# Local attention's length scaling on one Trainium2 core: queries scaled inside the exponential, keys scaled by POOL, and the order of the work laid anew

## The chip, the cores and the metric

The program runs on all 8 cores of one Trainium2 chip. Each core works on 4 of 32 sequences (256 tokens of 128 numbers) and no core waits for another. The metric is the device time of the slowest core, in microseconds (us). Before the change three runs took 489.27, 489.31 and 489.69 us, a median of 489.31 us.

Engines by their short names: PE is the matrix engine (PEld its weight loads), DVE the vector engine, ACT the scalar engine with its activation functions, POOL the GpSimd engine, SP the engine that issues DMAs. Each runs its own instructions in the order written; between engines, and between dependent instructions of one engine, semaphores hold an instruction back.

## The reference

Four stages follow one another for each sequence: a global attention (`attention`, layer 0), a feed-forward network with three hidden products (`network`), a second global attention (`attention`, layer 1), and two layers of a local transformer (`local` and `gated`). The change touches the local attention alone. Of it:

```
h = shift_token(x);  q, k, v = split(h @ wqkv)           # 8 heads of 64
q = l2norm(q) * qs;  k = l2norm(k) * ksc                 # t / clip(norm(t), 1e-12)
q, k = rotary_xpos(q, k)                                 # x * own + rotate_half(x) * other
sim = einsum(q * 8, k) over a window of 2 x 64 keys;  sim = where(mask, -max, sim)
out = softmax(sim) @ v;  x = x + out @ wo
```

## The kernel before

The last part of the program does 8 local batches on each core: m = 0 to 3 are the four sequences in layer 0, m = 4 to 7 the same in layer 1. For each m, three pieces of `LocalAttention` follow one another, and `gated` follows them.

`prep` (9 steps): PE makes the projection in six pieces of 128x512 (`use` 0 to 3 are query and key of token tile 0, query and key of tile 1; two more are the values). For each of the four, ACT squares it (`square`), DVE multiplies it with two rotary tables (`take_qk`, two instructions at L1220), sums the squares by head (L1222) and holds the sum above 1e-24 (the floor, L1226); POOL adds the two rotary halves into `qk` (`add_terms`, two instructions at L1399) and raises the held sum to the power -0.5 (`invert_length`, L1406), which gives `rlength`, one over the length. In steps 7 and 8 DVE multiplies `qk` with `rlength` (`to_unit`, two instructions of 128x512 each, L1235; step 7 does the queries of both tiles, step 8 the keys).

`turns` and `score`: PE transposes the scaled queries and keys (L1078) and ACT copies them out. For each of 4 pairs of heads PE writes mask plus scores into one PSUM region (L1097 to L1110), DVE finds the negated row maximum (`minus_max`, L1255), and ACT takes the exponential of score plus `minus_max` in four 128x128 instructions (L1351). The region is free for the next pair only when the fourth has ended.

`weigh`: PE transposes the probabilities and multiplies them with the values, DVE divides by the sum, PE transposes and multiplies with `wo`.

Nothing is scheduled at run time. Every piece is a generator for each engine, and `ORDERS`, a table of numbers for each engine at L1711, says how many steps of which generator come next. So each engine's instructions lie in a fixed order in which pieces of `attention` layer 1, both local layers and `gated` are mixed.

The lines that the steps below speak of are these two; the rest is in the functions printed under them:

```
pe.wait_ge(self.scaled_qk, 4 * m + 2 * which + 2)                  # turn(): before a transpose of queries or keys
act.wait_ge(self.max_found, PAIRS * m + pair + 1)                  # before the four exponentials
```

## Time and profile before

| what | value |
|---|---|
| median of three runs | 489.31 us |
| the profiled execution | 489.76 us |
| its span on the slowest core, first to last instruction | 487.9 us |
| busy in the span: PE, DVE, ACT, POOL | 390.2, 342.1, 285.1, 185.3 us |
| chain that ended last, by engine | PE 28%, DVE 28%, ACT 7%, issue 7%, DMA 4%, POOL 3% |
| spans of the eight cores | 484.0 to 487.9 us |

Busy time is the union of an engine's instructions, control instructions not counted. The chain is found by going back from the last instruction to what released it, or to the instruction before it on its engine. "Issue" in it is time in which the engine waited for nothing that the profile shows. The clock column (PEclk) is the clock granted to PE as a share of full speed.

### The profile page before, as it was taken

To read this page: it belongs to the slowest core of one execution; us is meant where nothing else is said; L and a number is where in the kernel's file an instruction comes from. 1 tells how busy PE (TensorE), PEld (TensorE's weight loads), DVE (VectorE), ACT (ScalarE), POOL (GpSimd) and SP (SyncE) were. 2 spreads that over 40 slices of the span, in tenths; PEclk is the share of its full clock that TensorE was granted. 3 is DMA by queue.
4 is the path that set the end of the run, shared out by engine and by line. 5 is a ranking of instruction groups with operands and counts; after the bars stand their busy time and mean duration, and the time that the engine had idled before them with its cause. 6 is when DMAs were issued, how large, how long until landed. Compare 5 with 4: busy or idle time off the path is not lost.

```text
span 487.9 us, 10177 instructions; the slowest of 8 cores (484.0 to 487.9 us)
## 1 busy us (share of the span) xinstructions
PE 390.2 (80%) x3624; PEld 264.8 (54%) x3624; DVE 342.1 (70%) x766; ACT 285.1 (58%) x601; POOL 185.3 (38%) x259
## 2 busy tenths in 40 slices
PE   4597877899867997687989789888788998887733
PEld 2233333467744674333436567767666777675522
DVE  5188898563245545678998899899898889756423
ACT  1426665774135324565777587898686878577411
POOL 2886631010011111212474756727481747312010
PEclk9999999899979998759999899999999999989965
DMA  7821130000002012720001251010101010001000
GB/s 210 199 66 43 41 88 6 3 1 1 0 1 69 0 43 53 198 61 19 3 5 24 50 138 34 2 34 2 35 1 34 2 37 1 12 15 44 1 21 12
DMA packets 26708, 19.62 MB, mean 40 GB/s; under 512 B 4225, under 2 KB 23298, under 8 KB 26658
## 3 DMA queue, kind: packets, MB, share of 16 engines
q1 hardware_dynamic: 26658, 18.97, 15.4%
q8 instruction: 30, 0.49, 0.4%
q14 instruction: 20, 0.16, 0.1%
HBM read 8.54 MB, written 0.52 MB: 19 GB/s over the span
## 4 chain that ended last, share of the span: by engine, by line
PE 28%; DVE 28%; ACT 7%; issue 7%; DMA 4%; POOL 3%; SPq 2%; DVEq 0%; POOLq 0%; ACTq 0%
PE psum L70 14%; DVE local_terms L1220 6%; DVE attention_row_max L573 3%; DVE local_length L1222 3%; DMA local_w_qkv<-in_local_w_qkv 2%; ACT local_prob_q L1351 2%; DVE local_minus_max L1255 2%; DVE local_qk L1235 2%; PE psum L1178 2%; PE psum L774 2%; PE psum L452 1%; PE psum L475 1%; SPq L264 1%; DVE gated_whole L1628 1%; ACT gated_gate L1580 1%
## 5 line engine op out<-in xcount | busy, mean ns | idle before, releaser
L573 DVE TENSOR_REDUCE attention_row_max<-psum 128x2 f32<-128x512 f32 x128 | 81.4, 682 | 34.2 <-PE psum L475 33.3
L604 ACT ACTIVATE attention_prob<-psum 128x512 f32<-128x512 f32 x128 | 70.1, 596 | 33.1 <-PE psum L480 32.4
L475 PE MATMUL psum<-attention_k_stack,attention_q_stack 64*128 64x256 bf16 x256 | 47.9, 304 | 22.3 <-DVE attention_row_max L573 15.4
L1406 POOL TENSOR_TENSOR local_rlength<-local_length_held,base_minus_half 128x8 f32<-128x8 f32 x32 | 55.8, 1744 | 0.0
L1399 POOL TENSOR_TENSOR local_qk<-local_terms 128x256 f32<-128x256 f32 x64 | 45.7, 735 | 22.3 <-DVE local_terms L1220 21.9
L70 PE MATMUL psum<-network_hid,network_h_parts 128*128 128x512 f32 x192 | 46.7, 397 | 0.5 <-DVE network_whole L860 0.4
L70 PE MATMUL psum<-local_w_qkv_parts,local_shifted_parts 128*128 128x512 f32 x144 | 45.1, 426 | 2.3 <-DVE local_shifted_parts L75 2.3
L475 PEld LDWEIGHTS psum<-attention_k_stack,attention_q_stack 64*128 64x128 bf16 x256 | 16.0, 99 | 56.4 <-DVE attention_row_max L573 35.1
L1351 ACT ACTIVATE local_prob_q<-psum,local_minus_max 128x128 f32<-128x128 f32 x128 | 36.6, 370 | 14.1 <-DVE local_minus_max L1255 13.7
L480 PE MATMUL psum<-attention_q_stack,attention_k_stack 64*128 64x256 bf16 x256 | 44.0, 291 | 0.8 <-ACT attention_prob L604 0.7
L1220 DVE TENSOR_TENSOR local_terms<-psum,local_rotary 128x512 f32<-128x512 f32 x64 | 40.9, 680 | 2.1 <-ACT local_squares L1306 1.9
L452 PE MATMUL psum<-attention_prob,attention_v_ones 128*32 128x256 f32 x512 | 39.2, 420 | 2.7 <-DVE attention_pv_t L549 1.4
L70 PEld LDWEIGHTS psum<-network_hid,network_h_parts 128*128 128x128 f32 x192 | 35.2, 188 | 10.3 <-issue 1.7
L70 PE MATMUL psum<-gated_normed_parts,gated_w_parts 128*128 128x256 f32 x144 | 25.6, 318 | 9.6 <-DVE gated_whole L1628 5.6
L634 POOL TENSOR_TENSOR attention_max_part<-attention_row_max,base_zeros 128x16 bf16<-128x16 f32 x16 | 3.9, 245 | 69.5 <-DVE attention_row_max L573 69.4
L70 PEld LDWEIGHTS psum<-local_w_qkv_parts,local_shifted_parts 128*128 128x128 f32 x144 | 24.2, 192 | 9.0 <-issue 2.9
L70 PEld LDWEIGHTS psum<-gated_normed_parts,gated_w_parts 128*128 128x128 f32 x144 | 20.8, 209 | 14.5 <-DVE gated_whole L1628 8.5
L295 PE MATMUL psum<-base_xT,attention_w_qk 128*128 128x256 f32 x32 | 16.5, 611 | 14.6 <-DMA attention_w_qk<-in_attn_w_qk 4.9
L452 PEld LDWEIGHTS psum<-attention_prob,attention_v_ones 128*32 128x32 f32 x512 | 17.9, 117 | 12.3 <-issue 4.6
L1306 ACT ACTIVATE local_squares<-psum 128x512 f32<-128x512 f32 x32 | 19.6, 617 | 7.4 <-PE psum L70 7.3
L1255 DVE TENSOR_REDUCE local_minus_max<-psum 128x4 f32<-128x512 f32 x32 | 21.8, 681 | 1.9 <-PE psum L1104 1.7
L105 POOL TENSOR_TENSOR attention_var_eps<-attention_mean_var,base_eps 128x2 f32<-128x2 f32 x8 | 1.9, 239 | 54.7 <-DVE attention_mean_var L100 54.7
(188 smaller groups left out, 942.8 us busy)
## 6 DMA issues: line engine op xcount, KB each, us to landing
attention_q_stack<-attention_qk_part SPq DMA_DIRECT2D x48, 64.0 KB, 2.0
attention_k_stack<-attention_qk_part SPq DMA_DIRECT2D x48, 64.0 KB, 2.0
local_v_middle<-local_v SPq DMA_DIRECT2D x12, 132.0 KB, 2.4
local_w_qkv<-in_local_w_qkv SPq DMA_DIRECT2D x2, 768.0 KB, 8.5
network_whole<-in_ffn_h SPq DMA_DIRECT2D x1, 1024.0 KB, 8.4
network_hid<-in_ffn_h SPq DMA_DIRECT2D x1, 1024.0 KB, 11.9
gated_w<-in_gated_w SPq DMA_DIRECT2D x2, 384.0 KB, 4.3
local_v_middle<-local_late_v SPq DMA_DIRECT2D x4, 132.0 KB, 2.3
```

The lines of the kernel that those rows point to most:

```text
L70: mm = nc.tensor.matmul(out, lhs(a), rhs(b), start=start and i == 0, stop=stop and i == len(PRODUCTS) - 1)
L452: mm = nc.tensor.matmul(self.pv[32 * r:32 * r + 32, g % 2, :], self.v_ones[m % RING][:, kt, V_WIDTH * h:V_WIDTH * h + 32], self.prob[(2 * ...
L475: return nc.tensor.matmul(self.scores_q[e][:, qt, :], q[first:first + GROUP_ROWS, u, P * qt:P * qt + P], k[first:first + GROUP_ROWS, u, :] ...
L480: return nc.tensor.matmul(self.scores_k[e][:, kt, :], k[first:first + GROUP_ROWS, u, P * kt:P * kt + P], q[first:first + GROUP_ROWS, u, :] ...
L573: nc.vector.tensor_reduce(self.row_max[(n + 1) % 2][:, :, 2 * u + e], self.scores_q[e], AX.X, ALU.max).then_inc(self.max_found, 1)
L604: nc.scalar.activation(self.prob[u % 4][:, e, :, :], self.scores_k[e], ACT.Exp, scale=float(HD) ** -0.5).then_inc(self.exp_done, 1)
L1220: nc.vector.tensor_tensor(self.terms[use % 2][:, f, :].rearrange("p (h d) -> p h d", d=LHD), heads, factor, ALU.mult).then_inc(self.terms_ ...
L1255: nc.vector.tensor_reduce(self.minus_max[pair][:, :, :], self.scores.rearrange("p e (t k) -> p e t k", t=2), AX.X, ALU.max, negate=True).t ...
L1306: nc.scalar.activation(self.squares[use % 2][:, :], self.qkv_ps[use % 2], ACT.Square).then_inc(self.squared, 1)
L1351: exp = nc.scalar.activation(self.prob_q[pair % PROB_Q_RING][:, e, tile, :], self.scores[:, e, P * tile:P * tile + P], ACT.Exp, bias=self. ...
L1399: nc.gpsimd.tensor_tensor(to[:, :, e, :], own[:, :, e, :], other[:, :, 1 - e, :], ALU.add).then_inc(self.added, 1)
L1406: nc.gpsimd.tensor_tensor(self.rlength[:, use, :], self.length2_held[:, use, :], self.consts["minus_half"][:, 0:LHEADS], ALU.pow).then_inc ...
```

## The change

Three things are changed, and the order of the work.

Queries stay unscaled. The scores are then too large by the query's length, which is one number for each row and head; the exponential gets `rlength` of its row as its `scale` operand, and the row maximum is multiplied with the same number first (`bias`, a new DVE instruction of 128x4 for each pair, 32 in all, at L1257 of the new kernel). The transposes of queries wait for the rotary sum (`added`) alone.

Keys are still scaled, one tile at a time (128x512), by POOL, each behind the power of its length (L1421). That is 16 instructions on POOL where DVE had 32 for queries and keys.

The floor moves from DVE to POOL (L1410), straight before the power. `rlength` becomes a ring of three, since the exponentials of a batch read it late.

All five `ORDERS` tables are new. The rows below are the core of the diff; of the tables one line stands for all.

```
--- before.py
+++ after.py
@@ -934,13 +934,15 @@
         self.terms = [sb(f"terms{i}", [P, 2, INNER]) for i in range(2)]
 
         self.mask_plain = self.terms[0][:, 0, :].rearrange("p (b n) -> p b n", b=2)
-        self.length2, self.length2_held, self.rlength = (sb(n, [P, 4, LHEADS]) for n in ("length2", "length2_held", "rlength"))
+        self.length2, self.length2_held = (sb(n, [P, 4, LHEADS]) for n in ("length2", "length2_held"))
+        self.rlength = [sb(f"rlength{i}", [P, 4, LHEADS]) for i in range(T_RING)]
         self.qk = [sb(f"qk{i}", [P, 4, INNER]) for i in range(2)]
         self.q_t = [(sb, sb, late)[i](f"q_t{i}", [P, PAIRS, SEQ]) for i in range(T_RING)]
         self.k_t = [(sb, sb, late)[i](f"k_t{i}", [P, PAIRS, SEQ]) for i in range(T_RING)]
         self.v = [(sb, sb, sb, late)[i](f"v{i}", [P, 2, LHEADS, V_ROW]) for i in range(RING)]
         self.v_middle = [sb(f"v_middle{i}", [P, LHEADS, V_ROW]) for i in range(RING)]
-        self.minus_max = [sb(f"minus_max{i}", [P, 2, 2]) for i in range(PAIRS)]
+        self.minus_max = [sb(f"minus_max{i}", [P, 2, 2]) for i in range(2)]
+        self.bias = [sb(f"bias{i}", [P, 2, 2]) for i in range(PAIRS)]
         self.prob_q = [sb(f"prob_q{i}", [P, 2, 2, P]) for i in range(PROB_Q_RING)]
         self.prob = [late(f"prob{i}", [P, 2, SEQ]) for i in range(PROB_RING)]
         self.denom = sb("denom", [P, 2, 2, 1])
@@ -963,14 +965,14 @@
         self.qkv_done, self.turned, self.scored, self.prob_turned, self.pv_done, self.o_turned, self.out_done = sems(
             "qkv_done", "turned", "scored", "prob_turned", "pv_done", "o_turned", "out_done")
 
-        self.terms_done, self.length_done, self.scaled_qk, self.max_found, self.inverted, self.scaled, self.out_written = sems(
-            "terms_done", "length_done", "scaled_qk", "max_found", "inverted", "scaled", "out_written")
+        self.terms_done, self.length_done, self.scaled_k, self.max_found, self.inverted, self.scaled, self.out_written = sems(
+            "terms_done", "length_done", "scaled_k", "max_found", "inverted", "scaled", "out_written")
 
         self.squared, self.v_ready, self.qk_taken, self.exp_done, self.prob_taken, self.o_ready = sems(
             "squared", "v_ready", "qk_taken", "exp_done", "prob_taken", "o_ready")
         self.ones_made, self.v_middle_in = sems("ones_made"), sems(*(f"v_middle_in{i}" for i in range(RING)))
 
-        self.added, self.held, self.rlength_done = sems("added", "held", "rlength_done")
+        self.added, self.held, self.rlength_done, self.bias_made = sems("added", "held", "rlength_done", "bias_made")
 
     N_TABLE_LOADS, N_TABLES = 6, 1
     N_ROTARY = 8
@@ -994,6 +996,10 @@
     def of(self, x, m):
         return x[:, SEQ * (m % BATCH):SEQ * (m % BATCH + 1)]
 
+
+    def of_queries(self, m, pair):
+
+        return self.rlength[m % T_RING][:, 0:4:2, 2 * pair:2 * pair + 2].rearrange("p t e -> p e t")
 
     def load_tables(self, sp):
         sp.wait_ge(*self.region_free)
@@ -1070,7 +1076,10 @@
             which = use % 2
             if m == 0 and use == 0:
                 pe.wait_ge(*self.turn_free)
-            pe.wait_ge(self.scaled_qk, 4 * m + 2 * which + 2)
+            if which:
+                pe.wait_ge(self.scaled_k, 2 * m + 2)
+            else:
+                pe.wait_ge(self.added, 8 * m + 6)
             self.take_misc(pe, (self.qk_taken, 4 * m + use + 1))
             for p in range(2):
                 for tile in range(2):
@@ -1219,20 +1228,9 @@
                 factor = self.rotary[layer][:, which, tile, f:f + 1, :].to_broadcast([P, LHEADS, LHD])
                 nc.vector.tensor_tensor(self.terms[use % 2][:, f, :].rearrange("p (h d) -> p h d", d=LHD), heads, factor,
                                         ALU.mult).then_inc(self.terms_done, 1)
+            at_least(dve, self.held, 4 * (m - 1) + use + 1)
             nc.vector.tensor_reduce(self.length2[:, use, :], self.squares[use % 2][:, :].rearrange("p (h d) -> p h d", d=LHD),
                                     AX.X, ALU.add).then_inc(self.length_done, 1)
-            at_least(dve, self.rlength_done, 4 * (m - 1) + use + 1)
-            dve.wait_ge(self.length_done, 4 * m + use + 1)
-            nc.vector.tensor_scalar(self.length2_held[:, use, :], self.length2[:, use, :], SQ_FLOOR, None,
-                                    ALU.max).then_inc(self.held, 1)
-
-        def to_unit(m, which):
-            dve.wait_ge(self.rlength_done, 4 * m + 3 + which)
-            for tile in range(2):
-                i = 2 * tile + which
-                x = self.qk[m % 2][:, i, :].rearrange("p (h d) -> p h d", d=LHD)
-                r = self.rlength[:, i, :].rearrange("p (h d) -> p h d", d=1).to_broadcast([P, LHEADS, LHD])
-                nc.vector.tensor_tensor(x, x, r, ALU.mult).then_inc(self.scaled_qk, 1)
 
         for m in self.batches(layer):
             for step in range(PREP_STEPS):
@@ -1240,8 +1238,6 @@
                     split_shifted(m)
                 if 1 <= step <= 4:
                     take_qk(m, step - 1)
-                if step in (7, 8):
-                    to_unit(m, step - 7)
                 yield
 
     def score_vector(self, dve, layer):
@@ -1250,10 +1246,15 @@
 
         for m in self.batches(layer):
             for pair in range(PAIRS):
+                dve.wait_ge(self.scored, PAIRS * m + pair + 1)
+                at_least(dve, self.bias_made, PAIRS * m + pair - 1)
+                minus_max = self.minus_max[pair % 2][:, :, :]
+                nc.vector.tensor_reduce(minus_max, self.scores.rearrange("p e (t k) -> p e t k", t=2),
+                                        AX.X, ALU.max, negate=True).then_inc(self.max_found, 1)
                 at_least(dve, self.exp_done, PAIRS * (m - 1) + pair + 1)
-                dve.wait_ge(self.scored, PAIRS * m + pair + 1)
-                nc.vector.tensor_reduce(self.minus_max[pair][:, :, :], self.scores.rearrange("p e (t k) -> p e t k", t=2),
-                                        AX.X, ALU.max, negate=True).then_inc(self.max_found, 1)
+                dve.wait_ge(self.max_found, PAIRS * m + pair + 1)
+                dve.wait_ge(self.rlength_done, 4 * m + 3)
+                nc.vector.tensor_tensor(self.bias[pair][:, :, :], minus_max, self.of_queries(m, pair), ALU.mult).then_inc(self.bias_made, 1)
                 yield
 
     def vector(self, dve, layer):
@@ -1344,13 +1345,14 @@
 
         for m in self.batches(layer):
             for pair in range(PAIRS):
-                act.wait_ge(self.max_found, PAIRS * m + pair + 1)
+                act.wait_ge(self.bias_made, PAIRS * m + pair + 1)
                 at_least(act, self.prob_turned, PAIRS * m + pair - PROB_Q_RING + 1)
                 for e in range(2):
                     for tile in range(2):
                         exp = nc.scalar.activation(self.prob_q[pair % PROB_Q_RING][:, e, tile, :],
                                                    self.scores[:, e, P * tile:P * tile + P], ACT.Exp,
-                                                   bias=self.minus_max[pair][:, e, tile:tile + 1])
+                                                   bias=self.bias[pair][:, e, tile:tile + 1],
+                                                   scale=self.of_queries(m, pair)[:, e, tile:tile + 1])
                 exp.then_inc(self.exp_done, 1)
                 yield
 
@@ -1401,16 +1403,30 @@
 
         def invert_length(m, use):
 
-            at_least(pool, self.scaled_qk, 4 * m)
+            at_least(pool, self.exp_done, PAIRS * (m - T_RING + 1))
+            at_least(pool, self.scaled_k, 2 * (m - T_RING + 1))
+            pool.wait_ge(self.length_done, 4 * m + use + 1)
+            at_least(pool, self.rlength_done, 4 * (m - 1) + use + 1)
+            nc.gpsimd.tensor_scalar(self.length2_held[:, use, :], self.length2[:, use, :], SQ_FLOOR, None,
+                                    ALU.max).then_inc(self.held, 1)
             pool.wait_ge(self.held, 4 * m + use + 1)
-            nc.gpsimd.tensor_tensor(self.rlength[:, use, :], self.length2_held[:, use, :],
+            nc.gpsimd.tensor_tensor(self.rlength[m % T_RING][:, use, :], self.length2_held[:, use, :],
                                     self.consts["minus_half"][:, 0:LHEADS], ALU.pow).then_inc(self.rlength_done, 1)
+
+        def to_unit(m, tile):
+            pool.wait_ge(self.rlength_done, 4 * m + 2 * tile + 2)
+            pool.wait_ge(self.added, 8 * m + 4 * tile + 4)
+            x = self.qk[m % 2][:, 2 * tile + 1, :].rearrange("p (h d) -> p h d", d=LHD)
+            r = self.rlength[m % T_RING][:, 2 * tile + 1, :].rearrange("p (h d) -> p h d", d=1).to_broadcast([P, LHEADS, LHD])
+            nc.gpsimd.tensor_tensor(x, x, r, ALU.mult).then_inc(self.scaled_k, 1)
 
         for m in self.batches(layer):
             for step in range(PREP_STEPS):
                 if 1 <= step <= 4:
                     add_terms(m, step - 1)
                     invert_length(m, step - 1)
+                if step in (2, 4):
+                    to_unit(m, step // 2 - 1)
                 if step == 7 and m == RING - 2:
 
                     pool.wait_ge(*self.late_free)
...
-        "project0 3, attention0 1, network 2, prep0 1, network 2, project0 3, network 2, project0 2, network 4, "
...
```

What the order does is seen where the instructions stand. On POOL, in the batch m = 5, before the change (143 and 144 are the two `terms` buffers, 149 is one of the two `qk` buffers):

```order
L1399 TENSOR_TENSOR local_qk_149<-local_terms_143 128x8x32 x2
L1406 TENSOR_TENSOR local_rlength<-local_length_held,base_minus_half 128x8
L1399 TENSOR_TENSOR local_qk_149<-local_terms_144 128x8x32 x2
L1406 TENSOR_TENSOR local_rlength<-local_length_held,base_minus_half 128x8
L1399 TENSOR_TENSOR local_qk_149<-local_terms_143 128x8x32 x2
L1406 TENSOR_TENSOR local_rlength<-local_length_held,base_minus_half 128x8
L1399 TENSOR_TENSOR local_qk_149<-local_terms_144 128x8x32 x2
L1406 TENSOR_TENSOR local_rlength<-local_length_held,base_minus_half 128x8
L105 TENSOR_TENSOR gated_var_eps<-gated_mean_var,base_eps 128x2
L108 TENSOR_TENSOR gated_rstd<-gated_var_eps,base_minus_half 128x2
```

And the first half of the same batch with the change (here 151 is that `qk` buffer, 149 the third `rlength` of the ring):

```order
L1401 TENSOR_TENSOR local_qk_151<-local_terms_143 128x8x32 x2
L1410 TENSOR_SCALAR local_length_held<-local_length_145 128x8
L1413 TENSOR_TENSOR local_rlength_149<-local_length_held,base_minus_half 128x8
L1401 TENSOR_TENSOR local_qk_151<-local_terms_144 128x8x32 x2
L1410 TENSOR_SCALAR local_length_held<-local_length_145 128x8
L1413 TENSOR_TENSOR local_rlength_149<-local_length_held,base_minus_half 128x8
L1421 TENSOR_TENSOR local_qk_151<-local_qk_151,local_rlength_149 128x512
```

Each part has a floor more, and behind every second one stands the multiplication of a key tile; the third part's rotary sums stand behind the first of them.

On DVE, where the last batch of layer 0 is scored and the first of layer 1 is made (164 to 167 are the row maxima of the pairs), before:

```order
L1220 TENSOR_TENSOR local_terms_143<-psum,local_rotary_135 128x512 x2
L1222 TENSOR_REDUCE local_length_145<-local_squares_141 128x8
L1226 TENSOR_SCALAR local_length_held<-local_length_145 128x8
L1220 TENSOR_TENSOR local_terms_144<-psum,local_rotary_135 128x512 x2
L1222 TENSOR_REDUCE local_length_145<-local_squares_142 128x8
L1226 TENSOR_SCALAR local_length_held<-local_length_145 128x8
L1628 SCALAR_TENSOR_TENSOR gated_whole_196<-psum,gated_b_0_180,gated_gate_195 128x256
L1235 TENSOR_TENSOR local_qk_148<-local_qk_148,local_rlength 128x512 x2
L1280 TENSOR_TENSOR local_x1T<-psum,base_xT 128x256
L1628 SCALAR_TENSOR_TENSOR gated_whole_197<-psum,gated_b_0_180,gated_gate_194 128x256
L1255 TENSOR_REDUCE local_minus_max_166<-psum 128x4
L1235 TENSOR_TENSOR local_qk_148<-local_qk_148,local_rlength 128x512 x2
```

And with the change (168 to 171 are `bias`, 147 is `rlength`):

```order
L1229 TENSOR_TENSOR local_terms_143<-psum,local_rotary_135 128x512 x2
L1232 TENSOR_REDUCE local_length_145<-local_squares_141 128x8
L1644 SCALAR_TENSOR_TENSOR gated_whole_200<-psum,gated_b_0_184,gated_gate_199 128x256
L1252 TENSOR_REDUCE local_minus_max_167<-psum 128x4
L1257 TENSOR_TENSOR local_bias_169<-local_minus_max_167,local_rlength_147 128x4
L1229 TENSOR_TENSOR local_terms_144<-psum,local_rotary_135 128x512 x2
L1232 TENSOR_REDUCE local_length_145<-local_squares_142 128x8
L1644 SCALAR_TENSOR_TENSOR gated_whole_201<-psum,gated_b_0_184,gated_gate_198 128x256
L1281 TENSOR_TENSOR local_x1T<-psum,base_xT 128x256
L1644 SCALAR_TENSOR_TENSOR gated_whole_202<-psum,gated_b_0_184,gated_gate_199 128x256
L75 TENSOR_TENSOR gated_hid_parts<-gated_whole_200,gated_hid_parts 128x256
L75 TENSOR_TENSOR gated_hid_parts<-gated_whole_201,gated_hid_parts 128x256
```

The floors behind L1222 and both pairs of L1235 are gone from the row, and every row maximum has a 128x4 multiplication straight behind it.

In the first half of the program hardly anything moves: of the first half of PE's rows more than nine in ten keep their place; the orders part a little after `prep0` begins.

## Rows read from the trace of the kernel before

**Rows 1.** Four stretches: busy us and instructions by engine, granted clock, DMA

```profile
205.00:235.00 30.00, 23.48 (x220) 11.28 (x221) 23.22 (x45) 18.69 (x38) 5.77 (x16) 0.78 0.16 42
235.00:320.00 85.00, 75.38 (x844) 51.08 (x843) 78.31 (x173) 60.60 (x141) 55.18 (x65) 0.98 0.14 37
320.00:440.00 120.00, 102.95 (x1244) 82.82 (x1243) 101.57 (x244) 92.71 (x211) 57.33 (x62) 0.99 0.07 17
440.00:488.00 48.00, 26.36 (x226) 20.29 (x224) 18.98 (x61) 16.74 (x38) 5.88 (x12) 0.78 0.08 20
```

**Rows 2.** DVE's groups from 235 to 440: busy us, mean ns, idle before

```profile
L1220 DVE TENSOR_TENSOR local_terms<-psum,local_rotary 128x512 f32<-128x512 f32 x64 | 40.9, 680 | 2.1 <-ACT local_squares L1306 1.9
L1222 DVE TENSOR_REDUCE local_length<-local_squares 128x8 f32<-128x512 f32 x32 | 21.5, 673 | 0.0
L1235 DVE TENSOR_TENSOR local_qk<-local_qk,local_rlength 128x512 f32<-128x512 f32 x32 | 21.3, 709 | 0.2 <-POOL local_rlength L1406 0.2
L1255 DVE TENSOR_REDUCE local_minus_max<-psum 128x4 f32<-128x512 f32 x30 | 20.4, 681 | 1.0 <-PE psum L1104 0.7
L1226 DVE TENSOR_SCALAR local_length_held<-local_length 128x8 f32<-128x8 f32 x32 | 6.6, 206 | 3.1
```

**Rows 3.** DVE in order of time: start, us, instruction, idle before

```profile
341.98 0.17 DVE L1226 TENSOR_SCALAR local_length_held<-local_length 128x8 f32<-128x8 f32 x1
342.09 0.48 DVE L1628 SCALAR_TENSOR_TENSOR gated_whole<-psum,gated_b,gated_gate 128x256 f32<-128x256 f32 x1
342.49 2.00 DVE L1235 TENSOR_TENSOR local_qk<-local_qk,local_rlength 128x512 f32<-128x512 f32 x2
...
346.03 1.29 DVE L1235 TENSOR_TENSOR local_qk<-local_qk,local_rlength 128x512 f32<-128x512 f32 x2 [0.21 <-POOL local_rlength L1406]
```

**Rows 4.** POOL in order of time, the same place and one 20 us later

```profile
342.07 1.88 POOL L1399 TENSOR_TENSOR local_qk<-local_terms 128x256 f32<-128x256 f32 x2
...
365.10 1.41 POOL L1399 TENSOR_TENSOR local_qk<-local_terms 128x256 f32<-128x256 f32 x2
```

**Rows 5.** POOL's groups, whole span

```profile
L1406 POOL TENSOR_TENSOR local_rlength<-local_length_held,base_minus_half 128x8 f32<-128x8 f32 x32 | 55.8, 1744 | 0.0
L1399 POOL TENSOR_TENSOR local_qk<-local_terms 128x256 f32<-128x256 f32 x64 | 45.7, 735 | 22.3 <-DVE local_terms L1220 21.9
...
L409 POOL TENSOR_TENSOR attention_qk_rest<-attention_qk,attention_qk_part 128x512 f32<-128x512 f32 x8 | 9.3, 1158 | 24.0 <-ACT attention_qk_part L374 22.6 <-issue 1.4
...
L634 POOL TENSOR_TENSOR attention_max_part<-attention_row_max,base_zeros 128x16 bf16<-128x16 f32 x16 | 3.9, 245 | 69.5 <-DVE attention_row_max L573 69.4
```

**Rows 6.** DVE's groups, whole span: the one arithmetic on 128x4 in SBUF

```profile
L845 DVE TENSOR_TENSOR network_s_half<-network_s_half,network_scales 128x4 f32<-128x4 f32 x1 | 0.2, 163 | 0.1
```

**Rows 7.** ACT's groups, whole span

```profile
L1351 ACT ACTIVATE local_prob_q<-psum,local_minus_max 128x128 f32<-128x128 f32 x128 | 36.6, 370 | 14.1 <-DVE local_minus_max L1255 13.7
...
L1580 ACT ACTIVATE gated_gate<-psum,gated_b 128x256 f32<-128x256 f32 x24 | 11.4, 475 | 17.8 <-PE psum L70 17.6
...
L1596 ACT ACTIVATE gated_normed<-psum,gated_gain_offset 128x256 f32<-128x256 f32 x8 | 4.7, 583 | 11.3 <-PE psum L1530 11.2
```

**Rows 8.** ACT in order of time: four exponentials and what follows

```profile
290.01 1.14 ACT L1351 ACTIVATE local_prob_q<-psum,local_minus_max 128x128 f32<-128x128 f32 x4
291.03 0.60 ACT L1334 COPY local_q_t<-psum 128x512 f32<-128x512 f32 x1
```

**Rows 9.** Chain of waits from 235 to 440, shares of those 205 us

```profile
by line: DVE local_terms L1220 14.0%; issue 11.5%; DVE local_length L1222 6.2%; PE psum L70 6.2%; ACT local_prob_q L1351 4.3%; DVE local_minus_max L1255 4.2%; DVE local_qk L1235 3.8%; DVE attention_row_max L573 3.3%; PE psum L1160 2.1%; PE 
```

**Rows 10.** Two stretches in which PE was busiest

```profile
285.00:310.00 25.00, 22.86 (x316) 17.75 (x313) 23.69 (x53) 19.77 (x51) 17.78 (x20) 1.00 0.22 62
385.00:410.00 25.00, 22.87 (x268) 18.18 (x267) 22.88 (x54) 21.16 (x48) 15.87 (x18) 1.00 0.08 19
```

**Rows 11.** Waits from 235 to 440: us in total, times, longest

```profile
POOL local_qk L1399 <- DVE local_terms L1220: 21.9, 17, 5.8
ACT local_prob_q L1351 <- DVE local_minus_max L1255: 11.7, 13, 1.5
```

**Rows 12.** Chain of waits at the end: start, us, what

```profile
444.93 2.06 DMA gated_shifted<-local_x1T
...
479.22 2.31 PE psum L70 x9
```

More of the change, by code:

```diff
@@ L1242, in prep_vector @@
                     take_qk(m, step - 1)
-                if step in (7, 8):
-                    to_unit(m, step - 7)
                 yield
@@ L1352, in score_scalar @@
                                                    self.scores[:, e, P * tile:P * tile + P], ACT.Exp,
-                                                   bias=self.minus_max[pair][:, e, tile:tile + 1])
+                                                   bias=self.bias[pair][:, e, tile:tile + 1],
+                                                   scale=self.of_queries(m, pair)[:, e, tile:tile + 1])
                 exp.then_inc(self.exp_done, 1)
```

61 lines of the change are left out of this document (38 added, 23 removed), and 386 rows, old and new, of the table ORDERS.

## The prediction

> **What bounds the kernel now.** I read the stretches first [rows 1]. Up to 235 us the program is the two global attentions and the network, which the change leaves alone. From 235 to 440 us lie the local batches: in these 205 us PE is busy 75.4 + 103.0 = 178.3 us (87%), DVE 78.3 + 101.6 = 179.9 us (88%), ACT 153.3 us (75%), POOL 112.5 us (55%). From 440 us on PE's clock falls to 0.78 of full speed and the last gated networks follow one another; the length scaling is over by then. So the change acts in those 205 us, and there DVE and PE are equally full. The reader is to see that neither alone is the bound.
>
> The groups of DVE say how full it is really [rows 2]. Its idle time before the big groups is 0 to 2.1 us each: when DVE stands idle it is seldom because it waits for another engine. POOL instead waits 21.9 us for the rotary terms and ACT 11.7 us for the row maximum [rows 11]: both wait for DVE. The chain of waits over the stretch [rows 9] agrees: L1220 14.0%, L1222 6.2%, L1255 4.2%, L1235 3.8%, and PE's projection 6.2%. DVE carries more of this chain than PE does, so taking work from DVE should be worth something, until PE stops it.
>
> **What leaves DVE.** The 32 multiplications at L1235 cover 21.3 us [rows 2]. The 32 floors at L1226: one starts at 341.98 and the next instruction at 342.09 [rows 3], so each occupies 0.11 us, and before each DVE is idle for 3.1 / 32 = 0.10 us until the sum it needs is written; 32 x 0.21 = 6.7 us. Together 28.0 us.
>
> **What comes to DVE.** 32 multiplications of 128x4, each straight behind the row maximum that it needs. The trace has no such place. The nearest rows are the 128x4 product of 163 ns [rows 6] and the floor, 0.21 us with its gap. I take the floor's price, 32 x 0.21 = 6.7 us. From below it is 32 x 0.16 = 5.2 us. From above it is the floor's mean duration of 206 ns [rows 2] with the same gap and no overlap, 0.31 us, which makes 9.8 us. Net, DVE loses 28.0 - 6.7 = 21.3 us (18.2 to 22.8), 179.9 to 158.6 us.
>
> **What comes to ACT.** Each exponential reads a second per-partition operand, the scale. With bias alone a 128x256 activation takes 475 ns, with scale and bias 583 ns [rows 7]: 108 ns more. 128 exponentials x 0.108 = 13.8 us, some 13 us of it in the stretch: 153.3 to 166. Four exponentials now start and hand on within 1.02 us [rows 8]; they will take 1.02 + 0.43 = 1.45 us. The bounds are nothing (if the second operand is fetched under the first) and 13.8 us. I take 13.8, since L1580 and L1596 differ in little else. The Trainium skill, page "ScalarE: Activation LUTs", section "What ACT_TABLE_LOAD costs", says that each pointer operand adds about 93 ns; by that the sum for ACT would be 11.9 us, and an estimate from that page moves the forecast by half a microsecond at most.
>
> **What comes to POOL.** 16 multiplications of a 128x512 key tile. The nearest row is POOL's 128x512 product of two fp32 tensors, 1158 ns (L409) [rows 5]: 16 x 1.16 = 18.5 us; with one operand broadcast it is hardly less, and at two of the 128x256 sums (2 x 735 ns) it would be 23.5 us. 32 floors of 128x8, priced at the small 128x16 instruction of 245 ns [rows 5], make 7.8 us. So 26 us (26 to 31), 112.5 to about 139 us, 68% of the stretch. It stays the emptiest engine. What is queued behind the key product on POOL is the next tile's rotary sum, which frees a `terms` buffer for DVE, so DVE could be held by it: POOL's work on a batch grows from 4 x (1.42 + 1.65) = 12.3 us to 4 x (1.42 + 1.65 + 0.25) + 2 x 1.16 = 15.6 us, while a batch comes every 205 / 8 = 25.6 us. On average there is room; in the dense places it must follow DVE's pace of about 3 us a part, and a part will cost it 3.9 us.
>
> The Trainium skill, page "GPSIMD Engine Reference", section "Engine selection", speaks against this move: a two-input elementwise instruction on a tile belongs on VectorE, as POOL takes about twice as long. The rows bear out the ratio in part: 1158 ns against 709 ns, 1.6 times. By the rule the multiplication is dearer; but only half of them move and the other half vanish, so the sum by the rule (16 x 1.42 = 22.7 us on POOL) differs from mine by 4 us of an engine with 66 us to spare.
>
> **What also goes.** DVE and POOL slow one another when both work from SBUF. At 342.49 the pair at L1235 took 2.00 us where the next took 1.29 [rows 3], and POOL's pair beside it 1.88 us where it else takes 1.41 [rows 4]. Half the reason for such meetings goes with L1235; the longer POOL products make new ones with the remaining splits and the new 128x4 product. I count this as zero.
>
> **The sum.** Two ways to it. By load: DVE 158.6, ACT 166, POOL 139, PE unchanged 178.3 us. PE becomes the fullest engine, and the most that it reached in 25 us was 22.87 (91.5%) [rows 10]. At that share the stretch takes 178.3 / 0.915 = 194.9 us, 10.1 less. By chain [rows 9]: L1235 leaves it with 3.8% of 205 = 7.8 us. L1222's 12.7 us are 12.7 / 0.6 = 21 passages, each with a floor behind it or beside it, 21 x 0.21 = 4.4 us. Against that L1255's 8.6 us are 12.7 passages, each with a bias behind it now, 12.7 x 0.21 = 2.7 us, and L1351's 8.8 us at (1.02 / 4) are 34 exponentials x 0.108 = 3.7 us. Net 12.2 - 6.4 = 5.8 us. The first is generous, since PE would have to hold its best share all through; the second holds if nothing overlaps better. I take the middle, 8 us. The profiled execution took 489.76 us (487.9 span and 1.9 around it), so 481.8; the median of the runs lies 0.45 lower: 481.3 us.
>
> The first 235 us I price at no change: they hold none of the changed instructions, and the new order leaves them nearly as they were. The last 45 us hang on the shift by DMA (2.06 us) and on gated products, alternately with ACT and DVE [rows 12], with only a few exponentials: no change either.
>
> **Rivals.**
> PE's waits stay (0.22). PE's 27 us of idle time lie between its own and ACT's, DVE's and POOL's steps; if these are a cycle of latencies and not DVE's load, DVE only gets idle time. What speaks for it: "issue" has 11.5% of the chain, which no engine's relief removes. Against it: hardly a wait of DVE's in rows 2. It would give some 2 us: 487.3 us.
> Everything that DVE gives up counts (0.13): PE is refilled to 95%, 178.3 / 0.95 = 187.7, 17 us less: 472 us. For it speaks that POOL's and ACT's waits are for DVE; against it that no stretch showed such a share.
> The score cycle gets longer and decides (0.14), slower than before. The scores have one PSUM region: mask and scores, maximum, bias, four exponentials, and only then the next pair. Each turn gets 0.21 + 0.43 = 0.64 us longer. With 12.2 us taken from the chain this loses from 12.2 / 0.64 = 19 pairs of 32 on the chain upwards; before it was about 13 (8.6 / 0.68). At 26 of 32 it is 16.6 - 12.2 = 4.4 us slower: 493.7 us.
> POOL becomes the bound in the dense places (0.05): a part costs it 3.9 us where it now costs 3.07, and if the 32 parts come at POOL's pace for half of them, 16 x 0.85 = 13.6 us are lost against 12 gained: 491 us.
> The forecast has 0.46. That the edit does not do what it says I rule out: the instructions stand in the order as described.
>
> A difference of 0.2% (1.0 us) is about what a measurement of this kernel can tell from none. Faster by more has the forecast, the refilled PE and most of the first rival: 0.46 + 0.13 + 0.16 = 0.75. Within it lies the rest of the first rival, 0.06. Slower has the last two, 0.19. The range takes in the chain's and the load's sum with their bounds (479 to 484), the first rival, and most of the second and third: 474 to 491. Around the forecast alone it is 478 to 485.
>
> **What would show it.** In the changed profile: DVE some 321 us busy in all (342.1 - 21.3), POOL 211, ACT 299, PE 390. The exponential about 478 ns, bias 0.16 to 0.21 us, the key product near 1.16 us. PE above 90% busy in the local stretch, which should be about 197 us long; ACT's wait for DVE at the exponential not above 11.7 us. The prediction is wrong if PE's share stays at 87%, if the exponentials carry over 10% of the chain, or if DVE is found waiting for POOL's sums.

## The result: 1.2% faster, and the profile after

The changed kernel took 483.84 us (median of 4 runs, 482.17 to 484.71) beside 489.5 us of the kernel before (median of 4, 489.27 to 496.08); the ratio is 0.9876 (95% interval 0.9845 to 0.9907). The 496.08 us belong to a slower state that single executions of these kernels show, and the ratios of this document leave such executions out. A second series of 6 runs gave 483.9 us and 0.9875 (0.9855 to 0.9894). So about 6.1 us are gone by the ratio (5.5 to 5.7 by the medians), where 8 were forecast.

The chips of the series differ by a few tenths of a per cent, so below each kernel is told by its ratio to the kernel before on the same chip, and by that ratio's distance from 1 times 489.3 us.

The page of the changed kernel begins so (span, busy time of each engine, the span in 40 slices):

```profile
span 481.8 us, 10238 instructions; the slowest of 8 cores (479.7 to 481.8 us)
...
PE 389.0 (81%) x3624; PEld 264.7 (55%) x3624; DVE 328.8 (68%) x734; ACT 299.5 (62%) x603; POOL 209.0 (43%) x307
...
PE   3568777799957998877889888989898999898733
...
DVE  5297988762136544577996968889697889756423
ACT  1334576784215433656768687989998989786311
POOL 1847931110011031212186968755768678502010
```

DVE fell from 342.1 to 328.8 us, ACT rose from 285.1 to 299.5, POOL from 185.3 to 209.0, PE stayed. The stretches that answer to [rows 1], with the same columns (busy us and instructions of PE, PEld, DVE, ACT, POOL; clock; DMA):

```profile
235.00:320.00 85.00, 76.18 (x859) 51.79 (x858) 71.83 (x158) 67.19 (x145) 65.89 (x89) 1.00 0.14 37
320.00:440.00 120.00, 106.88 (x1304) 84.50 (x1306) 96.57 (x241) 105.65 (x222) 70.94 (x89) 1.00 0.09 21
440.00:482.00 42.00, 23.04 (x160) 18.17 (x156) 15.53 (x48) 11.72 (x25) 4.96 (x10) 0.63 0.05 13
```

From 235 to 320 us DVE is at 71.8 us where it was 78.3. From 320 to 440 us PE is the fullest with 106.9 of 120 us (it was 103.0), and ACT is next with 105.7 (it was 92.7). The last exponential begins at 443.3 us where it began at 450.4:

```profile
L1351 ACT ACTIVATE local_prob_q<-psum,local_minus_max x128: 360/369/395, 270.0 to 450.4; 128x128 f32<-128x128 f32 x128
```
```profile
L1352 ACT ACTIVATE local_prob_q<-psum,local_bias,local_rlength x128: 447/458/529, 269.2 to 443.3; 128x128 f32<-128x128 f32 x128
```

(These two are the exponentials before and after: count, shortest, median and longest duration in ns, first and last start.) From there to the end it was 37.5 us and is 38.5; PE's mean granted clock in this tail was 0.72 and is 0.63 of full speed, and its 116 matmuls were busy for 18.3 us and are for 20.2. So the gain lies where it was looked for, between the first scores and the last.

The groups that changed, of POOL, ACT and DVE:

```profile
L1352 ACT ACTIVATE local_prob_q<-psum,local_bias,local_rlength 128x128 f32<-128x128 f32 x128 | 48.3, 462 | 11.4 <-DVE local_bias L1257 11.1
...
L1413 POOL TENSOR_TENSOR local_rlength<-local_length_held,base_minus_half 128x8 f32<-128x8 f32 x32 | 53.5, 1672 | 2.7
...
L1421 POOL TENSOR_TENSOR local_qk<-local_qk,local_rlength 128x512 f32<-128x512 f32 x16 | 16.7, 1045 | 1.3
...
L1257 DVE TENSOR_TENSOR local_bias<-local_minus_max,local_rlength 128x4 f32<-128x4 f32 x32 | 10.6, 330 | 2.7
...
L1410 POOL TENSOR_SCALAR local_length_held<-local_length 128x8 f32<-128x8 f32 x32 | 8.9, 279 | 0.0
```

The second operand costs an exponential 462 - 370 = 92 ns [rows 7]. The Trainium skill's page "ScalarE: Activation LUTs" says 93 ns in "What ACT_TABLE_LOAD costs", and here the trace agrees with it better than the nearest rows did (108 ns). POOL's key product is a little cheaper than its model L409 [rows 5], the floor a little dearer. The new product on DVE is the surprise: 330 ns on average, where 163 ns was the nearest row [rows 6]. The place to see why, in the timeline of the changed kernel (start and duration in us, the instruction), DVE first and then POOL beside it:

```profile
337.21 0.68 DVE L1252 TENSOR_REDUCE local_minus_max<-psum 128x4 f32<-128x512 f32 x1
337.98 1.02 DVE L1257 TENSOR_TENSOR local_bias<-local_minus_max,local_rlength 128x4 f32<-128x4 f32 x1
```
```profile
336.19 1.67 POOL L1413 TENSOR_TENSOR local_rlength<-local_length_held,base_minus_half 128x8 f32<-128x8 f32 x1
337.94 1.04 POOL L1421 TENSOR_TENSOR local_qk<-local_qk,local_rlength 128x512 f32<-128x512 f32 x1
```

POOL begins the key product at 337.94 and ends at 338.98; DVE's 128x4 product begins at 337.98 and ends at 339.00. It is held for all of POOL's instruction. The chain of waits on the page of the changed kernel follows only the last 13% of the span, so it says nothing of the local stretch, and the experiments must.

### The profile page after: what moved, and what is told of

It reads as the page before. It is cut to its first block and busy times, and to the rows that moved or that the text cites. A ratio compares the mean times of both kernels' runs of the same rounds, so it can differ in the third digit from the quotient of the medians.

```text
span 481.8 us, 10238 instructions; the slowest of 8 cores (479.7 to 481.8 us)
## 1 busy us (share of the span) xinstructions
PE 389.0 (81%) x3624; PEld 264.7 (55%) x3624; DVE 328.8 (68%) x734; ACT 299.5 (62%) x603; POOL 209.0 (43%) x307
## 5 line engine op out<-in xcount | busy, mean ns | idle before, releaser
L475 PE MATMUL psum<-attention_k_stack,attention_q_stack 64*128 64x256 bf16 x256 | 46.8, 301 | 25.0 <-DVE attention_row_max L573 17.3
L1352 ACT ACTIVATE local_prob_q<-psum,local_bias,local_rlength 128x128 f32<-128x128 f32 x128 | 48.3, 462 | 11.4 <-DVE local_bias L1257 11.1
L1401 POOL TENSOR_TENSOR local_qk<-local_terms 128x256 f32<-128x256 f32 x64 | 46.0, 739 | 20.4 <-DVE local_terms L1229 20.3
L1413 POOL TENSOR_TENSOR local_rlength<-local_length_held,base_minus_half 128x8 f32<-128x8 f32 x32 | 53.5, 1672 | 2.7
L452 PE MATMUL psum<-attention_prob,attention_v_ones 128*32 128x256 f32 x512 | 37.1, 403 | 2.5 <-DVE attention_pv_t L549 1.9
L70 PEld LDWEIGHTS psum<-local_w_qkv_parts,local_shifted_parts 128*128 128x128 f32 x144 | 23.9, 189 | 10.7 <-issue 5.1
L295 PE MATMUL psum<-base_xT,attention_w_qk 128*128 128x256 f32 x32 | 16.6, 615 | 14.7 <-DMA attention_w_qk<-in_attn_w_qk 6.6
L1644 DVE SCALAR_TENSOR_TENSOR gated_whole<-psum,gated_b,gated_gate 128x256 f32<-128x256 f32 x24 | 11.6, 482 | 20.6 <-ACT gated_gate L1596 20.4
L452 PEld LDWEIGHTS psum<-attention_prob,attention_v_ones 128*32 128x32 f32 x512 | 16.6, 113 | 12.0 <-issue 5.2
```

The source lines that it names most:

```text
L70: mm = nc.tensor.matmul(out, lhs(a), rhs(b), start=start and i == 0, stop=stop and i == len(PRODUCTS) - 1)
L295: mm = nc.tensor.matmul(self.misc[:, 0:SEQ], self.w_qk[layer][:, step, :], x, start=True, stop=True)
L452: mm = nc.tensor.matmul(self.pv[32 * r:32 * r + 32, g % 2, :], self.v_ones[m % RING][:, kt, V_WIDTH * h:V_WIDTH * h + 32], self.prob[(2 * ...
L475: return nc.tensor.matmul(self.scores_q[e][:, qt, :], q[first:first + GROUP_ROWS, u, P * qt:P * qt + P], k[first:first + GROUP_ROWS, u, :] ...
L1352: exp = nc.scalar.activation(self.prob_q[pair % PROB_Q_RING][:, e, tile, :], self.scores[:, e, P * tile:P * tile + P], ACT.Exp, bias=self. ...
L1401: nc.gpsimd.tensor_tensor(to[:, :, e, :], own[:, :, e, :], other[:, :, 1 - e, :], ALU.add).then_inc(self.added, 1)
```

## The experiments

Four questions: is it the instructions or the order; what do the two additions to the score cycle cost; does POOL hold anything; what is a microsecond of DVE worth.

| kernel | order | ratio to before | interval | us against before |
|---|---|---|---|---|
| changed | new | 0.9876 | 0.9845 to 0.9907 | -6.1 |
| e1_old_order | old | 1.0136 | 1.0121 to 1.0151 | +6.7 |
| e3_no_scale | new | 0.9796 | 0.9757 to 0.9835 | -10.0 |
| e8_no_scale_no_bias | new | 0.9716 | 0.9674 to 0.9758 | -13.9 |
| e10_old_no_scale_no_bias | old | 0.9953 | 0.9935 to 0.9971 | -2.3 |
| e9_key_head | new | 0.9840 | 0.9805 to 0.9874 | -7.8 |
| e11_old_key_head | old | 1.0104 | 1.0074 to 1.0133 | +5.1 |
| e4_floor_dve | new | 1.0090 | 1.0073 to 1.0107 | +4.4 |
| e12_new_load | new | 1.0111 | 1.0095 to 1.0128 | +5.4 |
| e13_old_load | old | 1.0307 | 1.0287 to 1.0327 | +15.0 |
| e6_max_psum | new | 0.9831 | 0.9815 to 0.9848 | -8.3 |
| e14_psum_again | new | 0.9819 | 0.9803 to 0.9835 | -8.9 |
| e15_after_again | new | 0.9875 | 0.9855 to 0.9894 | -6.1 |

**The instructions without the order.** The changed kernel with the five `ORDERS` tables of before:

```
- ORDERS = { ... the new tables ... }
+ ORDERS = { ... the tables of before ... }
```

> The changed instructions in the order of the kernel before: the five order tables are those of before, all else is as in the changed kernel. Theory A (the gain comes from the 32 multiplications and 32 floors that leave DVE; the new tables only follow them): most of the 6 us stays, 483 to 486 us, DVE busy about 329 us. Rival B (the new tables bring the gain and the instructions alone bring little, because POOL's key product now holds the rotary sums of the old order): 488 us or more, with PE's transposes of keys waiting for POOL.

495.77 us, 1.4% slower than before. The rival's time holds: the instructions alone lose 6.7 us, and the order gives 12.8. The wait that it names does not: from 235 to 440 us no transpose of keys waits for POOL's key product, and all transposes together wait 1.1 us for POOL, once, for a rotary sum. So the reason is not yet shown, since this run doesn't say which instruction the old order can't bear. Its stretch from 235 to 434 us on the slowest core, and the same of the changed kernel:

```profile
235.00:434.00 199.00, 167.86 (x1967) 124.75 (x1966) 157.53 (x365) 154.73 (x331) 137.28 (x175) 0.99 0.10 26
```
```profile
235.00:434.00 199.00, 178.78 (x2102) 133.09 (x2101) 164.44 (x385) 168.88 (x357) 135.93 (x175) 1.00 0.11 28
```

In equal time PE did 167.9 us of work against 178.8, DVE 157.5 against 164.4, ACT 154.7 against 168.9. No engine is full; each waits for others. The waits of the run in the old order (us in total, times, longest):

```profile
PE psum L1106 <- ACT local_prob_q L1352: 7.7, 10, 1.3
```
```profile
DVE local_shifted_parts L75 <- ACT local_shifted_parts L1302: 6.7, 5, 3.4
DVE gated_hid_parts L75 <- ACT gated_hid_parts L1603: 4.4, 3, 1.9
```

PE's masks waited 3.2 us for exponentials before the change, 7.7 here and 5.2 in the changed kernel. And DVE, which gave up 28 us of work, waits 6.7 and 4.4 us for ACT at two places where it had waited 1.2 and 0.7.

The transposes of queries and keys tell what the old order does with queries that are ready earlier (first and last start on the right, first the old order, then the new):

```profile
L1087 PE MATMUL psum<-base_ident,local_qk x128: 270/273/328, 263.1 to 442.6; 128*128 128x128 f32 x128
```
```profile
L1087 PE MATMUL psum<-base_ident,local_qk x128: 270/273/330, 254.7 to 427.6; 128*128 128x128 f32 x128
```

The first stood at 262.0 us before the change and stands at 263.1 here, though the last rotary sum that it needs ended at 252.5: the operand is there earlier, but PE comes to the transpose when its row says so. Over the eight batches the first transpose of queries stands 2.5 to 10.7 us behind that sum in the old order and 0.1 to 7.7 in the new one, where it is under 2 us for three of them (m = 0, 1 and 7). In the new order the first stands at 254.7, 5 us ahead of the end of the keys' scaling, and the last one at 427.6 in place of 438.5 before the change.

What the order gives isn't won at one place. The first exponential of the batches 0, 2, 4 and 6 begins 1.4, 2.2, 5.7 and 9.6 us earlier than in the old order, and the last exponential of all 12.4 us earlier.

The fourth corner, the instructions of before in the new order, wasn't run: the new order asks for transposes of queries ahead of DVE's steps that would scale them. So no run shows how much of the 12.8 us comes from using the unscaled queries earlier, and how much the new tables would give by themselves.

**The score cycle.** In `score_scalar` and `score_vector` (in e8 and e10 ACT waits for the row maximum, as it did before the change):

```
-    bias=self.bias[pair][:, e, tile:tile + 1],
-    scale=self.of_queries(m, pair)[:, e, tile:tile + 1])
+    bias=self.minus_max[pair % 2][:, e, tile:tile + 1])        # e3, e8, e10
...
-    nc.vector.tensor_tensor(self.bias[pair][:, :, :], minus_max, self.of_queries(m, pair), ALU.mult)   # e8, e10
```

> The changed kernel, but the exponentials read the row maximum itself as bias and have no scale operand; the product of the maximum with the length is still made and still waited for. It computes a softmax of unscaled scores: left out is the query's length. Theory A1 (ACT, busy 299.5 us, 168.9 of the 199 us of the local stretch, is now in the way): each exponential falls from 462 to about 370 ns, ACT by 11.8 us, and the time by 2 to 5 us. Rival (the second operand is hidden behind PE): within 1 us of the changed kernel's 483.8 us.

> The changed kernel in its new order, with both additions to the score cycle left out: no scale operand, and no product of the row maximum with the length (the exponential reads the maximum itself). Left out is the query's length. Without the scale operand alone the kernel took 479.8 us. Theory A2 (each of the 0.64 us by which the change lengthened the score cycle is still on the path): the product's 0.2 to 0.3 us for 32 pairs bring 3 to 6 us more, 474 to 477 us. Rival (the new order hides the product behind other work of DVE): 479 us, within 1 us of the run without scale.

> The changed instructions in the order of before (495.8 us), without scale operand and without the product of the maximum: left out is the query's length. Theory S (the old order fails because the score cycle is 0.64 us longer for each of 32 pairs): at least 12 us of it comes back, 478 to 484 us, below the kernel before. Rival C2 (it fails because POOL's key product stands ahead of the rotary sums): less than 6 us come back, 490 us or more.

Without the operand 3.9 us come back, without the product of the maximum another 3.9: 7.8 together in the new order, 9.0 in the old one. The intervals of e3 and e8 meet at 0.9757, so the sum is surer than its halves. The times of the first two theories (A1 and A2) hold: both additions are on the path. A2's wording does not: if each of the 0.64 us were on it for 32 pairs, 20.5 us would come back. For the third, neither S (12 us or more) nor C2 (less than 6) is right. The two additions cost nearly the same in either order, so the old order doesn't fail at the score cycle in particular. What is left there, the relief of DVE together with POOL's new work, is worth 2.3 us (1.4 to 3.2) against the kernel before.

**POOL.** It scales one of eight heads of a key tile:

```
-    nc.gpsimd.tensor_tensor(x, x, r, ALU.mult).then_inc(self.scaled_k, 1)
+    nc.gpsimd.tensor_tensor(x[:, 0:1, :], x[:, 0:1, :], r[:, 0:1, :], ALU.mult).then_inc(self.scaled_k, 1)
```

> The changed kernel in its new order; POOL scales the first head of each key tile alone (128x64 in place of 128x512), so 7 of 8 heads keep the key's length: left out is most of the key scaling. POOL gives up about 16 x 0.8 = 13 us. Theory A (POOL has slack, 209 of 482 us busy): within 1 us of 483.8 us, or 1 to 3 us faster only since DVE's products meet POOL less. Rival C (POOL's chain of sums, floor, power and key product holds the terms buffers and so DVE): 4 us or more faster.

> The changed instructions in the order of before (495.8 us), POOL scaling one of eight heads of each key tile: left out is most of the key scaling. Theory S: 1 to 3 us faster than 495.8. Rival C2 (POOL's key product holds the old order back): 8 us or more faster, 488 us or less.

POOL's busy time fell by 12 to 13 us, the time by 1.7 us in the new order and 1.6 in the old; in both orders the intervals with and without overlap. So the key product's load is hidden in either for the most part, and the two rivals (4 us or more, 8 us or more) fail.

That holds as long as the additions stand in the score cycle. Without them POOL is on the chain of waits. The chain reaches from about 99 us to the end in these two runs, as it does in the kernel before. Its shares by engine, first e10 in the old order, then e8 in the new one:

```profile
PE 32%; DVE 14%; POOL 13%; issue 8%; ACT 7%; DMA 4%; SPq 1%; DVEq 0%; POOLq 0%; ACTq 0%
```
```profile
PE 33%; DVE 14%; POOL 9%; ACT 9%; issue 9%; DMA 3%; SPq 1%; DVEq 0%; POOLq 0%; ACTq 0%
```

Before the change DVE had 28% and POOL 3%. So with the additions gone DVE's share is halved and POOL's rotary sums, powers and key products take up a part of it. That may be why the relief of DVE is worth 2.3 us and not more; no run relieved POOL there, so it is not shown.

**DVE.** The floor back behind the length sum on DVE, and, in two other kernels, 32 memsets that nobody waits for:

```
+    nc.vector.tensor_scalar(self.length2_held[:, use, :], self.length2[:, use, :], SQ_FLOOR, None, ALU.max)   # e4
-    nc.gpsimd.tensor_scalar(...)                                                                             # e4
...
     take_qk(m, step - 1)
+    at_least(dve, self.scratched, 4 * m + step - 1)                                                          # e12, e13
+    nc.vector.memset(self.scratch[:, :], 0.0).then_inc(self.scratched, 1)
```

> The changed kernel with the floor back on DVE, behind the length sum, as before the change. DVE gets 32 x 0.21 = 6.7 us, POOL loses 32 x 0.28 = 8.9 us. Theory A (DVE still sets the pace in part): 1 to 4 us slower, 485 to 488 us. Rival C (POOL's chain of sums, floor, power and key product sets it): 1 to 3 us faster. If both have slack: within 1 us.

> The changed kernel in its new order with load put on DVE: behind each of the 32 length sums DVE also writes 128x512 zeros into a buffer that nobody reads (0.5 to 0.6 us each by the memsets in the trace, some 18 us). Nothing waits for them but what stands behind them on DVE. Theory L (in the new order DVE's load is on the path nearly at its full price, as the floor's return showed, 10 us for 10.4 + 3.1 us of DVE): 12 us or more slower than 483.8, 495 to 502 us. Rival (DVE has slack there, and the floor cost its time as a link between the sum and the power): less than 6 us slower.

> The same zeros on DVE, with the changed instructions in the order of before (495.8 us). Theory L2 (the old order could not use what DVE gave up, so that DVE has slack in it): less than 8 us slower, under 504 us, and clearly less than in the new order. Rival (DVE sets the pace in both orders alike, and the old order loses elsewhere): as many us slower as in the new order.

The memsets in the new order, and with them the place that they take:

```profile
L1244 DVE MEMSET local_scratch<- 128x512 f32 x32 | 15.5, 485 | 1.8
```

They cost 11.5 us in the new order and 8.3 in the old one (15.0 - 6.7). Their own length overstates what DVE got: its busy time rose by 10.3 us in the new order (328.8 to 339.1), as other instructions became shorter, the product of the maximum above all (10.6 to 7.6 us in total). In the old order it rose by 11.3 (325.6 to 336.9). With the 1.8 us of idle time that makes 12.1 and 13.1 us of DVE, of which 95% and 63% are found in the time (83% and 65% by the mean busy time of the eight cores). So DVE has little slack in the new order and more in the old one. Theory L (12 us or more, 495 to 502 us) is met at its edge by 495.2 us, its rival (less than 6) fails. Of the pair for the old order neither is right: 8.3 us is a little above L2's 8 and, as L2 said, less than in the new order, but L2's ground, that DVE has slack there, holds for about a third of the load alone.

So the old order's poor return is no proof that DVE was free in it. Why work put behind the length sums costs more than work taken from the places of L1235 gives back is argued and not shown: what stands behind those places comes from PE and ACT at their old time.

The floor cost 10.5 us, more than either theory had. DVE's busy time rose from 328.8 to 335.6 us; with 3.1 us idle before the floors that makes 9.9 us more, and at the memsets' 95% it would be 9.4. So load on DVE accounts for it within the noise, and nothing is left that needs the link between sum and power. The floors themselves are long:

```profile
L1235 DVE TENSOR_SCALAR local_length_held<-local_length 128x8 f32<-128x8 f32 x32 | 10.4, 324 | 3.1
```

324 ns on average, where it took 206 ns in the kernel before [rows 2]. 18 of the 32 took 0.17 us, as most did before; the other 14 took 0.21 to 0.90 us, and each of these ended within 0.03 us of the end of a sum or product on POOL. The longest of them, and POOL beside it:

```profile
344.19 0.90 DVE L1235 TENSOR_SCALAR local_length_held<-local_length 128x8 f32<-128x8 f32 x1
```
```profile
344.02 1.04 POOL L1420 TENSOR_TENSOR local_qk<-local_qk,local_rlength 128x512 f32<-128x512 f32 x1
```

**A version that beats both.** The maxima go to unused columns of the scores' bank, so that their product has only one operand in SBUF:

```
-    self.minus_max = [sb(f"minus_max{i}", [P, 2, 2]) for i in range(2)]
+    self.minus_max = [psum[:, BANK * 2 + SEQ + 8 * i:BANK * 2 + SEQ + 8 * i + 4].rearrange("p (e t) -> p e t", e=2) for i in range(2)]
```

> The changed kernel with the row maxima written to unused columns of the scores' PSUM bank instead of SBUF, so that the product with the length has one operand from PSUM. In the changed kernel that product took 322 ns on average, 1.02 us at 337.98, where POOL's key product ran beside it. Theory D (two operands from SBUF wait for POOL, and each such wait lies on the score cycle): the product falls to about 170 ns, DVE by 5 us in all, the time by 1 to 3 us. Rival (these waits lie beside PE's work): product shorter, time within 1 us.

> The changed kernel with the row maxima in PSUM once more (481.1 us), beside the changed kernel on the same chip in the same hour. Theory D (the product of the maximum no longer waits for POOL, each wait on the score cycle): 2 to 4 us below the changed kernel, 480 to 482 us, clear of noise. Rival (the earlier difference lay between two chips or hours): within 1 us of it.

> The changed kernel once more, unchanged, as the measure for the run before it: 483 to 484.5 us, ratio to before 0.985 to 0.990.

```profile
L1257 DVE TENSOR_TENSOR local_bias<-psum,local_rlength 128x4 f32<-128x4 f32 x32 | 5.2, 163 | 2.7
```
```profile
L1257 DVE TENSOR_TENSOR local_bias<-local_minus_max,local_rlength 128x4 f32<-128x4 f32 x32 | 9.7, 302 | 2.7
```

163 ns in place of 302, and 480.86 against 483.9 us in the same series; the intervals (0.9803 to 0.9835, 0.9855 to 0.9894) don't touch, where those of the first pair (e6 and the changed kernel) had met. Theory D holds: 2.8 us by the table, for one line.

## Why the prediction came out near, and where its steps failed

**What bounds the kernel.** Right in that neither DVE nor PE alone was the bound. The memsets show DVE's price, the runs without the additions that of the score cycle, and PE reached 178.8 of 199 us, 89.8%, where the sum by load took 91.5%.

**The relief of DVE.** The amount that leaves was right. That it is worth 12.2 us by its share of the chain was wrong: in the order of before, all but the two additions gave 2.3 us, POOL's new work included. A share of the chain says what ended last there; it doesn't say how late the next one is. The old order holds PE's transposes where they are, and POOL's share of the chain there is 13% where it was 3%; which of the two limits the relief is open.

**What comes to DVE.** Mis-sized: 0.21 us with its gap was taken, 330 + 84 = 414 ns was measured, above my upper end of 0.31. The step behind it is "I count this as zero", for DVE and POOL meeting. I had the pair of 2.00 us in front of me [rows 3, 4] and priced only the large instructions; a small one can be held for the whole of a large one. The Trainium skill has this as a rule (below), and I had not weighed it. The run with the maxima in PSUM puts 2.8 us on it. In all DVE lost 13.3 us and not 21.3. Of the 8 us between, 4 are the product; nearly 3 more stand in two groups of the network's weights, which the change doesn't touch and of which the larger (4.0 us) took 1.9 us in the second series of the changed kernel.

**What comes to ACT and POOL.** 108 ns was 92; 13.8 us was 11.7. ACT's total of 299 us came out at 299.5, but only with help: the new order has two more table loads of 1.28 us. POOL's 211 us were 209.0.

**The additions on the chain.** 6.4 us priced, 7.8 and 9.0 measured. This was the best of the terms.

**The first 235 us and the order.** "The first 235 us I price at no change" was right: POOL's first rotary sum begins at 240.7 us, where it began at 240.0. The main step failed in the 205 us behind them. I gave the new order no term of its own there; the sum by chain took it as following the instructions. It is the largest term of all: -12.8 us with the additions in place, -11.6 without them (e10 to e8). The measured sum is +9.0 - 2.3 - 12.8 = -6.1 us, mine by chain 6.4 - 12.2 = -5.8: near the same total from other parts. That is a coincidence of two errors, a relief taken some 10 us too large and an order taken 12.8 us too small, and not a confirmation. And the forecast of 8 us was the middle between this sum and the one by load.

**The rivals.** The slower one (493.7 us, the score cycle gets longer) came near in the order of before at 495.8 us, but from other parts: 9.0 us for the additions where it had 16.6, and 2.3 of relief where it had 12.2; what it lacked was that a new order pays for it. "PE's waits stay" gave the relief some 2 us, and 2.3 is what it gave in the order of before without the additions. That POOL becomes the bound found nothing in either order while the additions stand; without them POOL is on 13% and 9% of the chain, which was not followed up.

## What to carry to other kernels

When instructions move in a kernel whose order is a fixed table, price three things apart: the work that leaves, the latency that is added to the tightest cycle, and the new table; then run the new instructions in the old table, as it tells at once which of them earned the gain. Work taken from the busiest engine can be worth far less than its length, here 2 us for 28 taken from DVE in the old order (with POOL's new work in it); the rest of the gain came with the new tables. And where DVE and POOL read SBUF at once, look at the smallest instruction on the tightest cycle first, and give it an operand from PSUM if it can have one.

## What the hardware showed that I had not expected

A 128x4 product on DVE with both operands in SBUF was held for the whole of POOL's 128x512 product beside it: 1.02 us in place of 0.16. It is not slowed by a share, it stands until POOL's instruction is done. Of the 32 products in this trace 13 lasted more than 0.2 us, and every one of them ended 0.02 us after a POOL instruction had ended: six after a key product, five after one of the two rotary sums (L1401), two after the sum at L1707. So seven of the 13 were held by work that POOL had before the change too. One of the thirteen, DVE and then POOL:

```profile
319.84 0.70 DVE L1257 TENSOR_TENSOR local_bias<-local_minus_max,local_rlength 128x4 f32<-128x4 f32 x1
```
```profile
319.48 1.04 POOL L1421 TENSOR_TENSOR local_qk<-local_qk,local_rlength 128x512 f32<-128x512 f32 x1
```

The same product with one operand in PSUM took 161 to 164 ns in all 32 instructions, with the same POOL work beside it. The floors above show that an instruction with one operand from SBUF and its output there can be held as well. The Trainium skill, page "SBUF — State Buffer", section "SBUF: two separate sides", says that DVE and GpSimd share a pair of ports as an exclusive lock for a whole instruction, and that a DVE instruction with two SBUF inputs takes part in it. By that rule the product with an operand in PSUM goes free and the other one stands until POOL is done, and the trace agrees for POOL's sums and products, with 0.86 us at the meeting of 337.98.

POOL's power of 128x8 reads SBUF too, but I found no product held by it. Here is one that runs in the middle of it, DVE and then POOL:

```profile
365.79 0.17 DVE L1257 TENSOR_TENSOR local_bias<-local_minus_max,local_rlength 128x4 f32<-128x4 f32 x1
```
```profile
364.38 1.81 POOL L1413 TENSOR_TENSOR local_rlength<-local_length_held,base_minus_half 128x8 f32<-128x8 f32 x1
```

0.17 us inside a power of 1.81 us. In the run e1_old_order six more products stand wholly inside such a power of 1.67 us, and each took 0.16 or 0.17. By the page's rule they would have been held, as the power reads SBUF; the measurement decides. So a long duration on POOL doesn't mean that DVE is held for all of it; why the power differs was not tried.
